# Router gates, expert weight split and a shared bias row in a two-FFN transformer block: eight cores, one sequence each

## The chip, the cores and the metric

The kernel runs on 8 cores of one Trainium2 chip. Each core takes one of the 8 sequences and the whole set of weights; the cores do not talk to each other. The metric is device time in microseconds of the slowest core. Engine names are those of the profile: PE (matrix engine, with PEld for its weight loads), DVE (vector), ACT (scalar), POOL (GpSimd), SP (the engine that issues most transfers).

## The reference, cut to what matters

```
x  = x + 0.5 * ffn(layernorm(x))        # FFN1
x  = x + attention(layernorm(x))        # second-order Taylor attention, untouched here
x  = x + 0.5 * ffn(layernorm(x))        # FFN2, same weights as FFN1

ffn(x):                                  # per sequence: 512 tokens, D=128, H=512, 8 experts
  probs = softmax(x @ gate_w.T + gate_b)
  dense_gate = probs where in the top 2 of 8, else 0        # 512 x 8
  h = relu(x @ w1[e] + b1[e]) ; y = h @ w2[e] + b2[e]       # all 8 experts are computed
  out = sum over e of dense_gate[:, e] * y[e]
```

## The kernel before, in words

Every product is made in three reduced-precision passes: each operand is split into a rounded part (`hi`, made by ACT) and the rest (`lo`, made by DVE or POOL), and PE computes hi·hi, hi·lo and lo·hi. `three` (L714) does that for the second product, `mm1` (L719) for the first. Tokens lie along the free axis, so a partition is a feature.

An FFN is a list of blocks (`ORDER`, L77). A block q is one expert e over either one half of the tokens (256 columns) or both (512 columns). FFN1 has blocks 0 to 12: expert 0 on each half, experts 1 to 3 on both halves at once, experts 4 to 7 on each half. FFN2 has blocks 13 to 25: experts 0 to 3 on each half, 4 to 6 on both, 7 on each half. Blocks are cut into units, 32 for each FFN. The PE loop (`ffn`, L955) runs over u: it issues `mm1(u)`, then what `misc` (L966) hangs on that u, then `mm2(u-3)`. The loops of ACT (L646), DVE (L1235) and POOL (L503) run over the same u. For a unit ACT makes the rounded relu (`round_h`, L544), DVE its rest (`split_h`, L1058). All engines work in program order and wait on semaphores; the order is written out by hand through tables that say in which u a step is issued.

Bias and layer norm by a trick: feature 127 of the normalised input is dropped and replaced by ones, so row 127 of `w1` can hold the bias. Since a normalised row sums to zero, row 127 of w1[e] has to be subtracted from rows 0 to 126. Before the change this is three steps for each expert: `spread_last` (L826) multiplies by a matrix with ones in its last row, so that PE writes row 127 to all partitions in PSUM; `shift_part` (L1176, DVE) subtracts that from the staged weights in SBUF; then `round_part` (L581, ACT) and `split_part` (L462 on POOL, L1182 on DVE) make hi and lo. The bias row itself is transposed by PE, rounded, split, and written into partition 127 of `w1h` and `w1l` by two transfers that ACT issues (`place_bias`, L554, L557). The very first `mm1` waits for both of them (`b1_placed`, L726).

The gate: for each route (FFN1 all tokens, FFN2 first half, FFN2 second half) PE makes logits, DVE picks the top two, PE transposes the gates (`transpose_gates`, L818) and ACT copies them to `gTs` (`copy_gT`, L570). Each of the 26 blocks then needs one row of gates on all 128 partitions: `gate_row` (L837, L847) is a matmul that selects row e and writes it to all partitions of the PSUM tile `Q`, and `copy_row` (L575, L579, ACT) copies it to one of three slots of `gate`. Rows are issued in unit `row_unit(q)` (L120), usually the block's last unit + 2. DVE applies it in `gate_y` (L1063, L1077) in unit `gate_unit(q)` (L125), the last unit + 4 as a rule, and POOL sums blocks (`add_gated`, L468). `Q` is one bank, so a row waits until ACT copied the row before.

SP issues all loads at the start in one list (L393 to L415): 16 weight parts of 256 KB, which alternate w1[e], w2[e] (parts 0, 1, 2, ...), and the small ones between them. It waits once in that list, at L400. After the loads SP only stores the result.

Before the first real matmul PE runs filler matmuls (`keep_busy`, L1008) that compute nothing.

Of the kernel before, what the change touches and what calls it, by code (L numbers as in the profile page):

```python
# [116 lines left out]
LATE_ROWS = {0: 7, 1: 8, FIRST_OF[FFN2] - 1: UNITS - 1, FIRST_OF[FFN2]: 4, FIRST_OF[FFN2] + 4: 13}  # L117


def row_unit(q):  # L120

    return LATE_ROWS.get(q, last_unit(q) + LAG - 1)

# [54 lines left out]
def macaron(nc, x_d, gamma_d, wq_d, wkv_d, wo_d, gw_d, gb_d, w1_d, b1_d, w2_d, b2_d, out_d):  # L178
    with ExitStack() as ctx:
# [48 lines left out]
        gTs = sb("gTs", [2 * E, T], F32R)  # L228
        pick = sb("pick", [2 * E, E, P], F32R)
# [68 lines left out]
        spread_full, last_row_ready = sem("spread_full"), sem("last_row_ready")  # L298
        w_shifted = [sem(f"w_shifted{e}") for e in range(E)]
# [5 lines left out]
        pick_ready, row_full, row_ready = sem("pick_ready"), sem("row_full"), sem("row_ready")  # L305
        ln_step, flat_ready, var_ready, rstd_ready, normed_ready = (
# [45 lines left out]
        def spread_of(e):  # L352
            return Q_bank if e < 5 else M
# [12 lines left out]

        def route_chunks(r):
            return slice(ROUTES[r][1], ROUTES[r][2])

        def rows_of(n):  # L370

            return slice(0, P - 1 if parts[n][0] == 1 else P)
# [4 lines left out]
        def _(sp):  # L377
# [18 lines left out]
            sp.dma_start(b1c[:, :], b1_d).then_inc(bias_loaded, 16)  # L396
            sp.dma_start(gwf[:, :], gw_d).then_inc(router_loaded, 16)
# [3 lines left out]
            sp.dma_start(gwf[P - 1:P, :], gb_d.unsqueeze(0)).then_inc(gb_loaded, 16)  # L401
            for e in (1, 2):
                load_part(2 * e)
                load_part(2 * e + 1)
            sp.dma_start(b2c[:, :], b2_d).then_inc(b2_loaded, 16)
            for e in (3, 4):
                load_part(2 * e)
                load_part(2 * e + 1)
# [12 lines left out]
        def _(pool):  # L421
# [4 lines left out]
            def constants():  # L426
# [25 lines left out]
            pool.memset(last_row[:, :], 1.0).then_inc(zeroed, 1)  # L452
            pool.wait_ge(zeroed, 2)
            pool.affine_select(out=last_row[:, :], in_=last_row[:, :], compare_op=ALU.is_ge, fill=0.0,
                               base=-(P - 1), pattern=[[0, P]], channel_multiplier=1).then_inc(last_row_ready, 1)
            pool.wait_ge(mhalf_ready, 1)
            inverse_deviation(LN1)
            inverse_deviation(LN1 + 1)
            for e in range(E):
# [43 lines left out]
            def ffn(f):  # L503
                for u in range(UNITS + LAG + 2):
# [17 lines left out]
                    if f == FFN1 and u == 27:  # L522
                        for n in range(PARTS):
# [5 lines left out]
            pool.wait_ge(ident_ready, 1)  # L529
            pool.tensor_tensor(pick[:, :, :], ident[0:2 * E, 0:E].unsqueeze(2).to_broadcast([2 * E, E, P]),  # L530
                               ident[0:2 * E, E:2 * E].unsqueeze(2).to_broadcast([2 * E, E, P]),
                               ALU.add).then_inc(pick_ready, 1)
# [10 lines left out]
        def _(act):  # L543
# [9 lines left out]

            def place_bias(n):  # L554

                act.wait_ge(b1_hi if n == 0 else b1_lo, 1)
                act.dma_start((w1h, w1l)[n][P - 1:P, :, :].rearrange("o e (k p) -> o (e k) p", k=KC).bitcast(F32),  # L557
                              b1r[:, n, :].bitcast(F32)).then_inc(b1_placed, 16)
# [11 lines left out]
            def copy_gT(r):  # L570
                act.wait_ge(gT_full, r + 1)
                c = route_chunks(r)
                act.activation(gTs[:, c.start * P:c.stop * P], M[0:2 * E, 0:(c.stop - c.start) * P], ACT.Copy).then_inc(gT_ready, 1)

            def copy_row(q):  # L575

                act.wait_ge(row_full, q + 1)
# [3 lines left out]
            def round_part(n):  # L581
                rows = rows_of(n)
                if parts[n][0] == 1:
                    act.wait_ge(w_shifted[parts[n][1]], 1)
                else:
                    act.wait_ge(w_loaded[n], 16)
                act.activation(part_hi[n][rows], stage[rows, n, :], ACT.Copy).then_inc(w_hi[n], 1)  # L587
# [58 lines left out]
            def ffn(f):  # L646
                for u in range(UNITS + LAG + 1):
# [65 lines left out]
        def _(pe):  # L713
# [5 lines left out]
            def mm1(v):  # L719
# [24 lines left out]
            def mm2(v):  # L744
# [661 lines left out]
```

## Time and profile before

| | us |
|---|---|
| time, median of 3 runs | 173.17 (171.88 to 175.12) |
| profiled execution, its time | 171.96 |
| profiled execution, span of the slowest core | 169.2 (other cores 165.6 to 169.1) |
| PE busy | 152.2 (90%) |
| DVE busy | 103.1 (61%) |
| ACT busy | 76.0 (45%) |
| POOL busy | 52.4 (31%) |

The span runs from the first to the last instruction of a core; the profiled time has 2.8 us more, which lie around it. Start times in the rows are counted from the start of the span. A matmul's duration includes its way through the engine, so what a matmul costs PE is read from the distance between starts. The granted clock (PEclk) is 1.00 at 2.4 GHz and 0.50 at 1.2 GHz.

### The profile page before, as it was taken

The page shows a single profiled execution, that of the slowest core. Times are in us where ns is not written, and L with a number is a line of the kernel's source. Part 1 is how long each engine was busy: PE and PEld are TensorE (multiplying, and loading weights), DVE is VectorE, ACT ScalarE, POOL GpSimd, SP SyncE. Part 2 cuts the span into 40 slices and gives each one's busy share as a digit, 9 for nine tenths or more (in the row PEclk, how much of TensorE's full clock was granted, in tenths as well). Part 3 has the DMA queues.
Part 4 walks back from the last instruction along what each step waited for, and adds up shares of the span by engine and source line. Part 5 has one row for each costly group of instructions (what it writes and reads, how often), then busy time and mean ns, then how long its engine had stood idle before and what let it go on. Part 6 is the DMA issues. An engine that isn't in the chain of part 4 may idle for free.

```text
span 169.1 us, 2944 instructions; the slowest of 8 cores (165.6 to 169.2 us)
## 1 busy us (share of the span) xinstructions
PE 152.2 (90%) x1061; PEld 124.0 (73%) x1061; DVE 103.1 (61%) x257; ACT 76.0 (45%) x159; POOL 52.4 (31%) x75
## 2 busy tenths in 40 slices
PE   7750899999999999988986999999997899999993
PEld 7530688667687899977974679689896788778792
DVE  1793269656768564594379472997696554565542
ACT  3051245576883574433663426343443344454420
POOL 2705255351817539031574001001111031033030
PEclk9997599999999999999999999999999999999999
DMA  4489950000000000000000000000000000000001
GB/s 127 113 211 241 291 152 2 0 0 0 2 0 4 0 2 0 4 0 0 0 4 0 4 0 0 6 0 0 6 0 0 0 0 4 0 0 0 0 0 62
DMA packets 7215, 5.22 MB, mean 31 GB/s; under 512 B 1122, under 2 KB 6178, under 8 KB 7202
## 3 DMA queue, kind: packets, MB, share of 16 engines
q1 hardware_dynamic: 7106, 5.01, 10.7%
q8 instruction: 8, 0.13, 0.3%
q14 instruction: 5, 0.04, 0.1%
q10 hardware_dynamic: 96, 0.03, 0.1%
HBM read 4.75 MB, written 0.26 MB: 30 GB/s over the span
## 4 chain that ended last, share of the span: by engine, by line
PE 72%; DVE 14%; issue 6%; ACT 3%; DMA 2%; SPq 1%; DVEq 0%; ACTq 0%
PE y L715 9%; PE y L717 7%; PE y L716 7%; PE z L736 6%; PE z L741 6%; PE z L737 6%; PE Q L847 4%; DVE hl L1060 3%; DMA b1c<-in_b 2%; PE DEN L741 2%; PE DEN L737 2%; PE DEN L736 2%; PE Q L835 2%; DVE xn L1108 2%; PE z L715 2%
## 5 line engine op out<-in xcount | busy, mean ns | idle before, releaser
L1060 DVE SCALAR_TENSOR_TENSOR hl<-z,hh 128x512 fp32r<-128x512 f32 x46 | 31.6, 689 | 28.4 <-ACT hh L547 28.1
L547 ACT ACTIVATE hh<-z 128x512 fp32r<-128x512 f32 x46 | 27.5, 598 | 43.0 <-PE z L741 42.0
L715 PE MATMUL y<-hh,w2h 128*128 128x256 f32 (+1 forms) x100 | 33.9, 339 | 0.0
L473 POOL TENSOR_TENSOR acc<-acc,gy 128x256 f32<-128x256 f32 (+1 forms) x18 | 16.7, 929 | 54.7 <-DVE gy L1077 54.7
L716 PE MATMUL y<-hl,w2h 128*128 128x256 f32 (+1 forms) x100 | 30.4, 304 | 0.0
L717 PE MATMUL y<-hh,w2l 128*128 128x256 f32 (+1 forms) x100 | 30.3, 303 | 0.0
L736 PE MATMUL z<-xTh,w1h 128*128 128x256 f32 (+1 forms) x76 | 23.9, 331 | 5.3 <-issue 5.3
L737 PE MATMUL z<-xTh,w1l 128*128 128x256 f32 (+1 forms) x76 | 22.4, 311 | 0.0
L715 PEld LDWEIGHTS y<-hh,w2h 128*128 128x128 f32 x100 | 18.8, 188 | 4.2 <-issue 1.7
L736 PEld LDWEIGHTS z<-xTh,w1h 128*128 128x128 f32 x76 | 14.8, 195 | 7.4 <-issue 6.5
L716 PEld LDWEIGHTS y<-hl,w2h 128*128 128x128 f32 x100 | 18.9, 189 | 1.1 <-issue 0.4
L1060 DVE SCALAR_TENSOR_TENSOR hl<-DEN,hh 128x512 fp32r<-128x512 f32 x18 | 12.4, 690 | 11.8 <-ACT hh L547 11.7
L717 PEld LDWEIGHTS y<-hh,w2l 128*128 128x128 f32 x100 | 18.8, 188 | 0.9
L741 PE MATMUL z<-xTl,w1h 128*128 128x256 f32 (+1 forms) x76 | 18.7, 311 | 0.0
L547 ACT ACTIVATE hh<-DEN 128x512 fp32r<-128x512 f32 x18 | 10.8, 599 | 15.7 <-PE DEN L741 15.7
L737 PEld LDWEIGHTS z<-xTh,w1l 128*128 128x128 f32 x76 | 14.9, 196 | 1.2 <-issue 0.5
L424 POOL TENSOR_TENSOR rstd<-var,mhalf 128x2 f32<-128x2 f32 x6 | 4.2, 700 | 35.7 <-DVE var L1099 29.4
L1077 DVE SCALAR_TENSOR_TENSOR gy<-y,b2c,gate 128x256 f32<-128x256 f32 (+1 forms) x21 | 11.4, 542 | 5.0 <-PE y L717 4.9
L741 PEld LDWEIGHTS z<-xTl,w1h 128*128 128x128 f32 x76 | 12.7, 196 | 0.7
L579 ACT ACTIVATE gate<-Q 128x256 f32<-128x256 f32 (+1 forms) x26 | 11.2, 430 | 3.7 <-PE Q L847 3.7
L465 POOL TENSOR_TENSOR w1l<-stage,w1h 127x512 fp32r<-127x512 f32 x7 | 9.4, 1353 | 10.7 <-ACT w1h L587 10.7
L847 PE MATMUL Q<-gTs,pick 16*128 16x256 f32 (+1 forms) x26 | 10.5, 405 | 1.5 <-ACT gate L579 1.5
(203 smaller groups left out, 268.6 us busy)
## 6 DMA issues: line engine op xcount, KB each, us to landing
stage<-in_w SPq DMA_DIRECT2D x16, 256.0 KB, 5.7
x<-in_x SPq DMA_DIRECT2D x2, 128.0 KB, 3.0
out<-x SPq DMA_DIRECT2D x2, 128.0 KB, 1.8
phq<-in_wkv SPq DMA_DIRECT2D x1, 128.0 KB, 5.5
phq<-in_wq SPq DMA_DIRECT2D x1, 64.0 KB, 5.3
wo<-in_wo SPq DMA_DIRECT2D x1, 64.0 KB, 5.0
b1c<-in_b SPq DMA_DIRECT2D x1, 16.0 KB, 3.6
gwf<-in_gw SPq DMA_DIRECT2D x1, 4.0 KB, 3.3
```

What stands on the lines that cost most here:

```text
L473: pool.tensor_tensor(acc[:, tokens(q)], acc[:, tokens(q)], gy[:, q % 2, 0:width(q)], ALU.add).then_inc(acc_done, 1)
L547: act.activation(hh[:, v % RING, :], z_of(v), ACT.Relu).then_inc(h_hi, 1)
L579: act.activation(gate[:, q % ROW_RING, 0:width(q)], Q_bank[:, 0:width(q)], ACT.Copy).then_inc(row_ready, 1)
L715: pe.matmul(out, a_hi, b_hi, start=start, stop=False)
L716: pe.matmul(out, a_hi, b_lo, start=False, stop=False)
L717: return pe.matmul(out, a_lo, b_hi, start=False, stop=stop)
L736: pe.matmul(out[:, cc * w:(cc + 1) * w], w1h[:, e, col], x_hi, start=(cc == 0), stop=False)
L737: pe.matmul(out[:, cc * w:(cc + 1) * w], w1l[:, e, col], x_hi, start=False, stop=False)
L741: mm = pe.matmul(out[:, cc * w:(cc + 1) * w], w1h[:, e, col], x_lo, start=False, stop=(cc == len(cols) - 1))
L847: pe.matmul(Q_bank[:, 0:width(q)], pick[:, ORDER[q][1], :], gTs[:, tokens(q)], start=True, stop=True).then_inc(row_full, 1)
L1060: dve.scalar_tensor_tensor(hl[:, v % RING, :], z_of(v), 0.0, hh[:, v % RING, :].bitcast(F32), ALU.max, ALU.subtract).then_inc(h_lo, 1)
L1077: dve.scalar_tensor_tensor(out, y_of(q), b2c[:, e:e + 1], gate[:, q % ROW_RING, 0:width(q)], ALU.add, ALU.mult).then_inc(gy_done, 1)
```

## The change

w1 is shifted in PSUM: one matmul with `less_last` (identity with its last row replaced by -1 in columns 0 to 126, and its last column zero) writes w1[e] minus its row 127 directly, and ACT and DVE read hi and lo from there, so `spread_last` and `shift_part` go. For expert 0, four small matmuls (`b1_col` times identity) put the bias row into the same PSUM tile ahead of that matmul, so its 128 rows are complete at once; the two bias transfers remain for experts 1 to 7 and are waited for at expert 1 (unit 4). DVE now makes the rest of all eight w1 parts, POOL that of all eight w2 parts. Loads are put in another order, with the bias second and without SP's wait. Six of 26 gate rows (blocks 0, 1, 13, 14, 17, 18) stay with PE and ACT. For the other 20 the gates are also transposed unsplit (`gTp`), SP stores them to a DRAM scratch and reads each row back, broadcast to 128 partitions, into its slot of `gate`; DVE waits for that transfer.

```diff
-LATE_ROWS = {0: 7, 1: 8, FIRST_OF[FFN2] - 1: UNITS - 1, FIRST_OF[FFN2]: 4, FIRST_OF[FFN2] + 4: 13}
+LATE_ROWS = {0: 7, 1: 8, FIRST_OF[FFN2]: 4, FIRST_OF[FFN2] + 4: 13}
+SELECTED = (0, 1, FIRST_OF[FFN2], FIRST_OF[FFN2] + 1, FIRST_OF[FFN2] + 4, FIRST_OF[FFN2] + 5)
+ROWS_FROM = (0, FIRST_OF[FFN2], FIRST_OF[FFN2] + 4, len(ORDER))
...
-HI_UNIT = {2: 0, 3: 0, 5: 1, 4: 2, 6: 5, 7: 6, 8: 8, 9: 9, 10: 11, 11: 12, 12: 13, 13: 14, 15: 15, 14: 16}
-SHIFT_UNIT = {2: 1, 3: 2, 4: 5, 5: 8, 6: 11, 7: 14}
-POOL_LO = {2: 0, 3: 1, 5: 2, 4: 3, 6: 6, 7: 7, 8: 9, 9: 10, 10: 12, 12: 14, 14: 16}
-DVE_LO = {1: 0, 11: 13, 13: 15, 15: 17}
+PROJECT_UNIT = {1: 1, 2: 2, 3: 4, 4: 6, 5: 9, 6: 12, 7: 15}
+HI_UNIT = {1: 1, 2: 2, 3: 3, 4: 3, 5: 4, 6: 5, 7: 6, 8: 7, 9: 9, 10: 10, 11: 12, 12: 13, 13: 14, 14: 16, 15: 17}
+POOL_LO = {1: 1, 3: 3, 5: 5, 7: 7, 9: 9, 11: 12, 13: 14, 15: 17}
...
+        def projected(e):
+            return y[:, 1, :] if e == 1 else Q_bank if e < 5 else M[:, :]
...
+            def gate_rows(r):
+                t = slice(ROUTES[r][1] * P, ROUTES[r][2] * P)
+                sp.wait_ge(gT_plain, r + 1)
+                sp.dma_start(gates_dr[:, t], gTp[QUAD:QUAD + E, t]).then_inc(gates_stored[r], 16)
+                sp.wait_ge(gates_stored[r], 16)
+                for q in range(ROWS_FROM[r], ROWS_FROM[r + 1]):
+                    if q not in SELECTED:
+                        e = ORDER[q][1]
+                        need(sp, gy_done, q - ROW_RING + 1)
+                        sp.dma_start(gate[:, q % ROW_RING, 0:width(q)],
+                                     gates_dr[e:e + 1, tokens(q)].to_broadcast([P, width(q)])
+                                     ).then_inc(row_loaded[q % ROW_RING], 16)
...
             sp.dma_start(x[:, chunks(0), :], xs[:, chunks(0), :]).then_inc(x_loaded[0], 16)
+            sp.dma_start(b1c[:, :], b1_d).then_inc(bias_loaded, 16)
             load_part(0)
             sp.dma_start(x[:, chunks(1), :], xs[:, chunks(1), :]).then_inc(x_loaded[1], 16)
...
+            sp.dma_start(b2c[:, :], b2_d).then_inc(b2_loaded, 16)
+            load_part(2)
             load_part(1)
-            sp.wait_ge(router_loaded, 16)
...
+            gate_rows(0)
+            gate_rows(1)
+            gate_rows(2)
             store(0)
...
+            def first_bias():
+                act.wait_ge(bias_loaded, 16)
+                act.wait_ge(b1_col_zeroed, 1)
+                act.activation(b1_col[:, :, P - 1], b1c[:, 0:KC], ACT.Copy).then_inc(b1_col_ready, 1)
...
             def copy_gT(r):
                 act.wait_ge(gT_full, r + 1)
                 c = route_chunks(r)
+                if r > 0:
+                    act.wait_ge(gates_stored[r - 1], 16)
+                act.activation(gTp[QUAD:QUAD + E, c.start * P:c.stop * P], M[QUAD:QUAD + E, 0:(c.stop - c.start) * P],
+                               ACT.Copy).then_inc(gT_plain, 1)
                 act.activation(gTs[:, c.start * P:c.stop * P], M[0:2 * E, 0:(c.stop - c.start) * P], ACT.Copy).then_inc(gT_ready, 1)
...
+            first_bias()
             round_bias()
             place_bias(0)
+            place_bias(1)
             round_part(0)
-            place_bias(1)
             round_xT(LN1)
             round_xT(LN1 + 1)
-            round_part(1)
...
                     pe.wait_ge(w_lo[2 * e], 1)
-                    if v == 0:
+                    if e == 1:
                         pe.wait_ge(b1_placed, 32)
...
                 for c in range(c0, c1):
+                    pe.matmul(M[QUAD:QUAD + E, (c - c0) * P:(c - c0 + 1) * P], gates[:, c, :], ident[:, :], start=True, stop=True)
...
-            def spread_last(e):
+            def project_weights(e):
                 if e == 0:
+                    pe.wait_ge(ident_ready, 1)
+                    pe.wait_ge(b1_col_ready, 1)
+                    for k in range(KC):
+                        pe.matmul(projected(0)[:, k * P:(k + 1) * P], b1_col[:, k, :], ident[:, :],
+                                  start=(k == 0), stop=False)
+                    pe.wait_ge(less_last_ready, 1)
+                elif e == 2:
+                    pe.wait_ge(w_lo[0], 1)
                 elif e == 5:
                     pe.wait_ge(gT_ready, 1)
+                elif e != 1:
+                    pe.wait_ge(w_lo[2 * (e - 1)], 1)
+                pe.wait_ge(w_loaded[2 * e], 16)
+                pe.matmul(projected(e), less_last[:, :], stage[:, 2 * e, :],
+                          start=(e != 0), stop=True).then_inc(w_projected[e], 1)
...
                 if q == 0:
-                    pe.wait_ge(w_shifted[4], 1)
+                    pe.wait_ge(w_lo[8], 1)
...
                 for q in range(len(ORDER)):
-                    if ffn_of(q) == f and row_unit(q) == u:
+                    if ffn_of(q) == f and row_unit(q) == u and q in SELECTED:
                         gate_row(q)
...
             pe.wait_ge(filler_ready, 1)
-            keep_busy(10)
+            keep_busy(6)
             pe.wait_ge(ident_ready, 1)
             transpose_bias()
-            keep_busy(4)
-            spread_last(0)
+            keep_busy(2)
+            project_weights(0)
             transpose_xn(LN1)
             transpose_xn(LN1 + 1)
-            spread_last(1)
             keep_busy(3)
...
-                dve.wait_ge(row_ready, q + 1)
+                if q in SELECTED:
+                    dve.wait_ge(row_ready, selected_before(q) + 1)
+                else:
+                    dve.wait_ge(row_loaded[q % ROW_RING], loads_of(q))
...
                     after_split(f, u)
+                    if f == FFN1:
+                        for e in range(1, E):
+                            if HI_UNIT[2 * e] == u:
+                                split_part(2 * e)
```

## Rows read from the trace of the kernel before

**Rows 1.** Busy time by stage: us, each engine's busy time, PEclk, DMA share, GB/s

```profile
11.70:17.10 5.40, 0.00 (x0) 0.00 (x0) 1.22 (x5) 1.15 (x2) 2.48 (x2) 0.85 0.89 240
17.10:20.00 2.90, 2.83 (x9) 2.12 (x9) 0.55 (x1) 1.11 (x2) 0.00 (x0) 0.50 0.87 233
20.00:24.30 4.30, 4.30 (x23) 3.29 (x21) 2.12 (x4) 1.69 (x3) 2.58 (x3) 0.73 0.83 240
24.30:28.00 3.70, 3.70 (x24) 3.09 (x24) 3.30 (x15) 1.86 (x5) 1.65 (x10) 1.00 0.02 5
...
54.00:71.00 17.00, 17.00 (x127) 15.57 (x126) 9.68 (x16) 8.71 (x19) 8.48 (x11) 1.00 0.00 1
...
132.00:145.00 13.00, 13.00 (x77) 10.70 (x76) 6.46 (x12) 5.53 (x11) 2.22 (x3) 1.00 0.00 1
```

**Rows 2.** The chain that ended last, in order of time: start, us, what

```profile
2.18 3.50 DMA b1c<-in_b
...
11.69 5.47 issue
...
44.26 0.86 PE M L835 x2
...
163.62 0.45 PE M L772 x4
```

**Rows 3.** Transfers by issue: size, median us from issue to landing

```profile
out<-x SPq DMA_DIRECT2D x2, 128.0 KB, 1.7
...
gwb<-in_gw SPq DMA_DIRECT2D x1, 4.0 KB, 2.9
...
w1h<-b1r ACTq DMA_DIRECT2D x1, 16.0 KB, 3.6
...
w1l<-b1r ACTq DMA_DIRECT2D x1, 16.0 KB, 7.9
```

**Rows 4.** Timeline of PE, FFN1, units of 256 columns: start, us, instruction

```profile
54.70 0.28 PE L736 MATMUL z<-xTh,w1h 128*128 128x256 f32 x1
...
55.49 0.38 PE L847 MATMUL Q<-gTs,pick 16*128 16x256 f32 x1
...
56.62 0.28 PE L736 MATMUL DEN<-xTh,w1h 128*128 128x256 f32 x1
...
58.02 0.28 PE L736 MATMUL z<-xTh,w1h 128*128 128x256 f32 x1
```

**Rows 5.** Timeline of PE, FFN2, units of 512 columns

```profile
143.70 0.39 PE L736 MATMUL z<-xTh,w1h 128*128 128x512 f32 x1
...
145.72 0.39 PE L736 MATMUL DEN<-xTh,w1h 128*128 128x512 f32 x1
...
147.12 0.40 PE L736 MATMUL z<-xTh,w1h 128*128 128x512 f32 x1
```

**Rows 6.** Timeline of PE, FFN1, unit 31 with two gate rows

```profile
77.04 0.40 PE L741 MATMUL z<-xTl,w1h 128*128 128x256 f32 x2
...
78.77 0.38 PE L715 MATMUL y<-hh,w2h 128*128 128x256 f32 x1
```

**Rows 7.** Timeline of PE: three places where it waits for DVE (idle before, releaser)

```profile
75.57 0.44 PE L792 MATMUL M<-ident,xa 128*128 128x128 f32 x2 [0.56 <-DVE xa L1108]
...
119.43 0.44 PE L792 MATMUL M<-ident,xn 128*128 128x128 f32 x2 [0.19 <-DVE xn L1108]
...
128.88 0.39 PE L822 MATMUL M<-ident,gates_hl 128*16 128x128 f32 x2 [0.91 <-DVE gates_hl L1173]
```

**Rows 8.** Groups by line: count, busy us, mean ns, idle before and its releaser

```profile
L1060 DVE SCALAR_TENSOR_TENSOR hl<-z,hh 128x512 fp32r<-128x512 f32 x46 | 31.6, 689 | 28.4 <-ACT hh L547 28.1
L547 ACT ACTIVATE hh<-z 128x512 fp32r<-128x512 f32 x46 | 27.5, 598 | 43.3 <-PE z L741 42.2 <-issue 1.0
...
L587 ACT ACTIVATE w1h<-stage 127x512 fp32r<-127x512 f32 x8 | 5.0, 624 | 3.5 <-DVE stage L1179 3.5
```

**Rows 9.** Timeline of PE: second product of unit 4, the first behind gate row 0

```profile
33.58 0.50 PE L715 MATMUL N<-hh,w2h 128*128 128x512 f32 x1
```

More of the change, by code:

```diff
@@ L116, with selected_before @@
 FIRST_UNITS = [min(v for v, (p, _) in enumerate(UNIT) if p == q) for q in range(len(ORDER))]
-LATE_ROWS = {0: 7, 1: 8, FIRST_OF[FFN2] - 1: UNITS - 1, FIRST_OF[FFN2]: 4, FIRST_OF[FFN2] + 4: 13}
+LATE_ROWS = {0: 7, 1: 8, FIRST_OF[FFN2]: 4, FIRST_OF[FFN2] + 4: 13}
+SELECTED = (0, 1, FIRST_OF[FFN2], FIRST_OF[FFN2] + 1, FIRST_OF[FFN2] + 4, FIRST_OF[FFN2] + 5)
+ROWS_FROM = (0, FIRST_OF[FFN2], FIRST_OF[FFN2] + 4, len(ORDER))
 def row_unit(q):
     return LATE_ROWS.get(q, last_unit(q) + LAG - 1)
+def selected_before(q):
+    return sum(p < q for p in SELECTED)
 def gate_unit(q):
@@ L228, in macaron @@
         gTs = sb("gTs", [2 * E, T], F32R)
+        gTp = sb("gTp", [QUAD + E, T])
+        gates_dr = nc.dram_tensor("gates_dr", (E, T), F32, kind="Internal").ap()
         pick = sb("pick", [2 * E, E, P], F32R)
@@ L305, in macaron @@
         pick_ready, row_full, row_ready = sem("pick_ready"), sem("row_full"), sem("row_ready")
+        gT_plain, gates_stored = sem("gT_plain"), [sem(f"gates_stored{r}") for r in range(len(ROUTES))]
+        row_loaded = [sem(f"row_loaded{n}") for n in range(ROW_RING)]
         ln_step, flat_ready, var_ready, rstd_ready, normed_ready = (
@@ L350, in z_of, with source_of @@
             return z_banks[Z_BANK[v]]
-        def spread_of(e):
-            return Q_bank if e < 5 else M
+        def projected(e):
+            return y[:, 1, :] if e == 1 else Q_bank if e < 5 else M[:, :]
+        def source_of(n):
+            return projected(parts[n][1]) if parts[n][0] == 1 else stage[:, n, :]
         def tokens(q):
@@ L365, in y_of, with loads_of @@
             return y_banks[Y_BANK[q]][:, 0:width(q)]
+        def loads_of(q):
+            return 16 * sum(p % ROW_RING == q % ROW_RING and p not in SELECTED for p in range(q + 1))
         def route_chunks(r):
@@ L370, in rows_of @@
         def rows_of(n):
-            return slice(0, P - 1 if parts[n][0] == 1 else P)
+            return slice(0, P - 1 if parts[n][0] == 1 and n > 0 else P)
         block = ctx.enter_context(nc.Block())
@@ L458, in _ @@
             inverse_deviation(LN1 + 1)
+            pool.tensor_tensor(pick[:, :, :], ident[0:2 * E, 0:E].unsqueeze(2).to_broadcast([2 * E, E, P]),
+                               ident[0:2 * E, E:2 * E].unsqueeze(2).to_broadcast([2 * E, E, P]),
+                               ALU.add).then_inc(pick_ready, 1)
             for e in range(E):
@@ L527, in ffn @@
                         pool.memset(denA, 0.0).then_inc(attn_cst, 1)
[L529 to L532, printed above, removed]
             ffn(FFN1)
@@ L583, in round_part @@
                 if parts[n][0] == 1:
-                    act.wait_ge(w_shifted[parts[n][1]], 1)
+                    act.wait_ge(w_projected[parts[n][1]], 1)
                 else:
                     act.wait_ge(w_loaded[n], 16)
-                act.activation(part_hi[n][rows], stage[rows, n, :], ACT.Copy).then_inc(w_hi[n], 1)
+                act.activation(part_hi[n][rows], source_of(n)[rows, :], ACT.Copy).then_inc(w_hi[n], 1)
             def scale_weights(step):
@@ L751, in mm2 @@
                     need(pe, gy_done, last_in(Y_BANK, q) + 1)
+                    if q == 1:
+                        pe.wait_ge(w_lo[2], 1)
                 for cc in range(T // w):
@@ L854, in centre_weights @@
                 pe.wait_ge(centre_ready, 1)
-                pe.wait_ge(w_shifted[E - 1], 1)
+                pe.wait_ge(w_lo[2 * (E - 1)], 1)
                 pe.wait_ge(gT_ready, 1)
@@ L864, in keys_values @@
                     pe.wait_ge(wkv_ready, 1)
-                    pe.wait_ge(row_ready, FIRST_OF[FFN2])
+                    pe.wait_ge(row_ready, selected_before(FIRST_OF[FFN2]))
                 else:
@@ L967, in misc @@
                 if f == FFN1:
-                    for e in range(2, E):
-                        if SHIFT_UNIT[e] - 1 == u:
-                            spread_last(e)
+                    for e in range(1, E):
+                        if PROJECT_UNIT[e] == u:
+                            project_weights(e)
                 for q in range(len(ORDER)):
-                    if ffn_of(q) == f and row_unit(q) == u:
+                    if ffn_of(q) == f and row_unit(q) == u and q in SELECTED:
                         gate_row(q)
@@ L1174, in gate_values @@
                                   ALU.subtract).then_inc(gates_ready, 1)
-            def shift_part(e):
-                dve.wait_ge(spread_full, e + 1)
-                dve.tensor_tensor(stage[0:P - 1, 2 * e, :], stage[0:P - 1, 2 * e, :], spread_of(e)[0:P - 1, :],
-                                  ALU.subtract).then_inc(w_shifted[e], 1)
             def split_part(n):
@@ L1184, in split_part @@
                 dve.wait_ge(w_hi[n], 1)
-                dve.tensor_tensor(part_lo[n][rows], stage[rows, n, :], part_hi[n][rows].bitcast(F32),
+                dve.tensor_tensor(part_lo[n][rows], source_of(n)[rows, :], part_hi[n][rows].bitcast(F32),
                                   ALU.subtract).then_inc(w_lo[n], 1)
@@ L1236, in ffn @@
                 for u in range(UNITS + LAG + 2):
-                    if f == FFN1:
-                        for e in range(2, E):
-                            if SHIFT_UNIT[e] == u:
-                                shift_part(e)
-                        for n in range(PARTS):
-                            if DVE_LO.get(n) == u:
-                                split_part(n)
                     for q in range(len(ORDER)):
@@ L1250, in ffn @@
                     after_split(f, u)
+                    if f == FFN1:
+                        for e in range(1, E):
+                            if HI_UNIT[2 * e] == u:
+                                split_part(2 * e)
             def before_split(f, u):
@@ L1336, in _ @@
             normed(LN1)
-            shift_part(0)
             normed(LN1 + 1)
@@ L1341, in _ @@
             split_xT(LN1 + 1)
-            shift_part(1)
             dve.wait_ge(router_loaded, 16)
```

48 lines of the change are left out of this document (22 added, 26 removed).

## The prediction, made before the change was run

> **What bounds the kernel now.** I read the busy time by stage first [rows 1]. Two kinds of stage stand out. From 54 to 71 us and from 132 to 145 us PE is busy all of the time and DVE and ACT only half of it: there an instruction that PE no longer issues is time saved. From 11.7 to 17.1 us PE does nothing at all, although the loads run. The chain says the same from the other side [rows 2]: its longest single piece is 5.47 us of "issue" from 11.69 us, a wait that the profile can't put down to an engine. In the code the first `mm1` waits there for the two bias transfers, and the second of them, `w1l<-b1r`, took 7.9 us to land against 3.6 us for the first [rows 3]. The clock pays too: 0.85 on average over the idle 5.4 us, then 0.50 for 2.9 us and 0.73 over 4.3 us [rows 1]. That is 5.2 us of work at 1.2 GHz, so 2.6 us lost. From there on it is 1.00 in the stages shown. The change touches both kinds of stage.
>
> **Part 1: 20 gate rows leave PE and ACT.** What a row costs PE is read from distances between starts. A unit of 256 columns with a row takes 54.70 to 56.62, 1.92 us; the next, without one, 56.62 to 58.02, 1.40 us [rows 4]. A row of 256 columns thus costs 0.52 us, though its own duration is 0.38. With 512 columns it is 2.02 against 1.40, so 0.62 us [rows 5]. Removed are blocks 2 to 12 (three of 512 columns, eight of 256) in FFN1 and 15, 16, 19 to 25 (three of 512, six of 256) in FFN2.
>
> FFN1: blocks 2 to 4 give 3 x 0.62 = 1.86 us, blocks 5 to 9 give 5 x 0.52 = 2.6 us. Blocks 11 and 12 stand together in unit 31, where the second waits for ACT's copy of the first: the last pass of `mm1` starts at 77.04 and leaves PE free at about 77.27, the second product starts at 78.77, so 1.5 us go [rows 6]. Block 10 (unit 29) I cost at nothing: behind it, at 75.57, PE waits for DVE's layer norm already, and what is saved ahead of that wait lengthens it [rows 7]. FFN1: 6.0 us.
>
> FFN2: blocks 15 and 16 lie ahead of two more waits for DVE, at 119.43 and 128.88 [rows 7], so nothing. Blocks 19, 20, 24 and 25 give 4 x 0.52, blocks 21 to 23 give 3 x 0.62: 3.9 us.
>
> Added on PE: plain transposes of the gates, two passes for each chunk of 128 tokens, 8 in route 0 and 4 each in routes 1 and 2. Four such passes (L772) take 0.45 us [rows 2]. The 0.45 of routes 1 and 2 stand on the path (PE waits for the gates in front of the second): minus 0.9, so FFN2 gives 3.0 us. ACT's extra copies, 0.6 us or less each [rows 8], have a unit or more before the gate row that needs them, and ACT is rid of 20 row copies.
>
> The transfers that replace the rows must be hidden. SP has nothing else to do by then. The store of 16 KB and a broadcast load of 128 or 256 KB are not in this trace; the nearest rows are 1.7 us for 128 KB to DRAM and 2.9 us for a 4 KB broadcast from one DRAM row; the far end is 7.9 us in the loaded queue [rows 3]. I take 2.5 and 3.3 us, since the queues are empty (DMA share 0.00 after the loads [rows 1]): 5.8 us. Block 2 has five units and the wait of unit 7 (part 2) between the gates' copy (unit 6) and its `gate_y` (unit 11), some 10 us. The tightest is block 19: gates copied late in unit 12, used in unit 17, 5 x 1.4 = 7 us, so about 1 us to spare. Every later load is issued when the block three places earlier is done, six units of 1.4 = 8.4 us ahead. So I cost the transfers at nothing. If both took 7.9 us, block 2 would be some 6 us late and block 19 some 9 us.
>
> **Part 2: the start.** The first `mm1` no longer waits for the bias transfers. What is late next is expert 0's own weights. The bias lands at 5.7 us now [rows 2]; two places earlier in the list, 4.8. Then PE transposes it (0.3), runs 4 filler passes, 8 passes of 128 columns for the bias row and 2 of 512 for the shift (0.86 [rows 2]). At 0.11 us a pass this ends at 7.3, at half clock at 9.4. ACT (0.62) and DVE (0.69 [rows 8]) follow with hand-offs: 8.8 to 10.9 us. I take 11.0, the slow end, as PE starts cold and has fewer fillers. Against 17.16 (11.69 + 5.47) that is 6.2 us, and with no long idle time the 2.6 us of cold clock come back too: 8.8 us.
>
> But the change puts new waits on PE, which works in order. `project_weights(3)` in unit 4 waits for `w_lo[4]`, which DVE makes behind `split_h(3)`. From the end of `mm1(3)` that is 0.2 us until ACT starts (a last pass takes 0.40 [rows 6], of which 0.23 are its slot), 0.60, then 0.69 and 0.69 on DVE [rows 8]: 2.2 us, of which `mm2(0)` and `mm1(4)` (1.4) cover all but 0.8. DVE also has the routing steps in these units (it is busy 3.30 of 3.70 us there [rows 1]); I add another 0.8. `project_weights(4)` in unit 6 waits for `w_lo[6]` the same way: 0.9. `gate_row(0)` in unit 7 waits for `w_lo[8]`, made behind `split_h(7)` of that very unit, with no work between: 2.2 us plus ACT's `round_part(8)` (0.62) ahead of `round_h(7)`: 2.8. Behind each waiting matmul stands the next `mm2`, and all of ACT and DVE behind that. Together 5.3 us. Further, the 8 plain passes of route 0 (0.9), and `project_weights(1)`, formerly done in the idle time ahead of unit 0, is now in line (0.86). So the second product of unit 4, at 33.58 now [rows 9], is earlier by 8.8 - 5.3 - 0.9 - 0.9 = 1.7 us in effect: most of what the start gains is given back to these waits. Bounds for this part: 7.0 if the waits are hidden, below zero (-1) if the clock stays low longer or DVE is later.
>
> DVE loses eight `shift_part` and POOL three splits; both are off the path after unit 8, so nothing.
>
> **The sum.** 1.7 + 6.0 + 3.0 = 10.7 us. The profiled execution took 171.96 us (span 169.2), so 161.3; from the median of 173.17 it would be 162.5. I forecast 162.0.
>
> **Rivals.**
>
> *The clock falls in the new wait of unit 7.* For: PE lost its clock in the idle time from 11.7 us [rows 1]. Against: 0.85 over 5.4 us means that only the last 1.6 us were at half clock, so PE had then been idle for 3.8 us, and I expect 2.8; the three waits in [rows 7], up to 0.91 us, cost no clock. Price as before: 2.6 us, so 164.6. Chance 0.12.
> The Trainium skill speaks for this rival (TensorE: Matmul & The Clock Gate, section "Loop structure matters more than you think"): a loop that makes the matmuls wait between bursts lets the engine go cold. By that rule alone, the time is this rival's.
>
> *The new waits cost little.* ACT and DVE have less other work than before (no row copies, no `shift_part`), and blocks 10, 15, 16 pay their 0.52 too. With 1.5 us of waits in place of 5.3: 162.0 - 3.8 - 1.5 = 156.7. Against it: the order of the instructions, by which `gate_row(0)` can't be earlier than two DVE passes after `mm1(7)`. Chance 0.13.
>
> *The bias wait only moves.* `mm1(4)` now waits for both bias transfers (experts 1 to 7). It comes at 11.0 + 2.8 (four `mm1`) + 1.7 (two shifts) + 0.7 (`mm2(0)`) = 16.2 at the earliest, as the logits stand in between as well. The second is issued about 2 us after the bias has landed, by 6.8, and is there at 14.7 if it takes its 7.9 us: 1.5 us to spare. The loads are issued more densely than before; if it lands at 19, the time is up to 162.0 + 2.8 = 164.8. Chance 0.07.
>
> *Late rows: slower than before.* A row load is given 8.4 us by the ring of three slots. If a broadcast of one DRAM row to 128 partitions on eight cores takes L us, three blocks last L instead of 8.4, and each row of 256 columns costs (L - 8.4) / 3. The gain of 10.7 us is gone when 14 such rows cost 0.76 each, at L = 10.7; at L = 12 they cost 16.8 in all, so 179. For it: 7.9 us has been seen in the loaded queue. Against: 2.9 us for the one broadcast shown [rows 3], and empty queues. Chance 0.04.
>
> **How the numbers follow.** The forecast has 0.64, the others 0.12, 0.13, 0.07 and 0.04. 157.0 to 167.0 takes in the first three rivals but for the far side of the second, the bounds of the start, and the 1.2 us between profiled execution and median; it leaves out the late rows. About 2% (3.5 us) can be told from no change. Faster by more than that is every case but late rows and a start with everything against it: 0.92; within 2%: 0.05; slower: 0.03.
>
> **What would show it.** Right: the first `mm1` at 10 to 12 us and no clock of 0.50 behind it; PE idle for nearly 3 us ahead of gate row 0, released by DVE's split; units without a row 1.40 us throughout; the wait at 75.57 and the one at 119.43 longer by some 0.5 us; row loads in 2 to 4 us, and no `gate_y` that waits for a transfer. Wrong: `gate_y` waiting for `gate<-gates_dr`; `mm1(4)` waiting for the bias; or the time between unit 0 and unit 8 no longer than before, which would mean that the new waits are not there.

## The result and the profile after

163.91 us, the median of 5 runs (162.39 to 164.35), against 173.17 in 5 runs of the kernel before on the same chip: a ratio of 0.952, interval 0.943 to 0.961. The change makes the kernel some 8 to 9 us faster (7 to 10 by the interval). Times here are medians of all runs, and ratios leave out slow runs, in which the cores of one die or both ran longer at a lower clock. The forecast was 162.0; the profiled execution took 163.91 with a span of 162.2, so 1.7 us lie around the span, where it was 2.8.

The first view to read is that of the cores, since the time is that of the slowest.

```profile
core 2: 157.5 us, clock 0.986
...
core 4: 162.2 us, clock 0.966
core 5: 157.4 us, clock 1.000
core 6: 159.1 us, clock 0.989
```

Core 5 never lost TensorE's clock and is 4.8 us shorter than core 4, which did. All that follows has to be read twice, on an undisturbed core and on the one that sets the time. From the page of the slowest core, the first line and the two on the row loads:

```profile
PE 144.9 (89%) x1053; PEld 121.1 (75%) x1053; DVE 99.2 (61%) x252; ACT 70.6 (44%) x143; POOL 47.9 (30%) x73
...
gate<-gates_dr SPq DMA_DIRECT2D x14, 128.0 KB, 2.9
gate<-gates_dr SPq DMA_DIRECT2D x6, 256.0 KB, 3.2
```

The transfers that replace gate rows land in 2.9 and 3.2 us, where 3.3 was forecast, and the list of DVE's waits has no line that names them.

Next the start, on the timeline of core 4 (start, us, engine, instruction; in brackets the idle time before it and what released it):

```profile
8.43 1.88 POOL L494 TENSOR_TENSOR pick<-ident 16x1024 fp32r<-16x1024 f32 x1
8.50 2.16 DVE L1168 TENSOR_SCALAR xn<-x,mv,rstd 128x127 f32<-128x127 f32 x2 [0.16 <-POOL rstd L457]
8.66 0.60 ACT L631 ACTIVATE w1h<-Q 128x512 fp32r<-128x512 f32 x1 [4.10 <-DVE b1r L1386]
...
10.58 0.68 DVE L1239 TENSOR_TENSOR w1l<-Q,w1h 128x512 fp32r<-128x512 f32 x1
...
10.72 0.44 PE L838 MATMUL N<-ident,xn 128*128 128x128 f32 x2 [1.89 <-DVE xn L1168]
...
11.79 0.56 PE L780 MATMUL z<-xTh,w1h 128*128 128x256 f32 x1
...
21.27 1.12 PE L890 MATMUL Q<-stage,less_last 128*128 128x512 f32 x2 [1.07 <-DVE w1l L1239]
...
25.81 1.13 PE L890 MATMUL Q<-stage,less_last 128*128 128x512 f32 x2 [0.61 <-DVE w1l L1239]
...
29.45 0.40 PE L785 MATMUL z<-xTl,w1h 128*128 128x512 f32 x1
29.59 0.57 ACT L631 ACTIVATE w1h<-Q 127x512 fp32r<-127x512 f32 x1
30.06 0.57 ACT L581 ACTIVATE hh<-z 128x512 fp32r<-128x512 f32 x1
30.66 0.69 DVE L1115 SCALAR_TENSOR_TENSOR hl<-z,hh 128x512 fp32r<-128x512 f32 x1 [4.11 <-ACT hh L581]
31.33 0.68 DVE L1239 TENSOR_TENSOR w1l<-Q,w1h 127x512 fp32r<-127x512 f32 x1
32.07 0.58 PE L903 MATMUL Q<-gTs,pick 16*128 16x256 f32 x1 [2.22 <-DVE w1l L1239]
32.57 0.80 PE L759 MATMUL N<-hh,w2h 128*128 128x512 f32 x1
33.17 0.63 PE L760 MATMUL N<-hl,w2h 128*128 128x512 f32 x1
```

The first `mm1` starts at 11.79 where it stood at 17.16 [rows 2], and the idle piece of 5.47 us is gone. The three waits that the prediction named are there: 1.07 us in unit 4, 0.61 in unit 6, 2.22 in unit 7, 3.9 in all. The last can be read step by step: ACT's round, its relu, DVE's split and DVE's `w1l` follow each other from 29.59 to 32.01, and PE stands until they are done. A fourth wait the prediction had not named: 1.89 us ahead of the second transposes of `xn`, since DVE's pair of `xn` took 2.16 us beside POOL's `pick`. The same pair for the first half of the tokens took 0.58.

Behind gate row 0 the slots of the passes tell the clock: the second product's first pass takes 0.80 us on core 4, 0.50 in [rows 9]. The busy time by stage, cores 4 and 5 (columns as in [rows 1]):

```profile
core 4: us, PE busy (x) PEld busy (x) DVE busy (x) ACT busy (x) POOL busy (x), PEclk, DMA share, GB/s
...
28.00:32.00 4.00, 1.84 (x13) 1.33 (x11) 1.34 (x3) 2.13 (x4) 0.00 (x0) 0.98 0.09 18
32.00:36.00 4.00, 3.93 (x9) 2.45 (x9) 0.50 (x2) 0.84 (x2) 0.00 (x0) 0.50 0.43 100
36.00:40.00 4.00, 4.00 (x11) 2.85 (x11) 1.58 (x3) 2.34 (x7) 1.28 (x1) 0.67 0.29 82
```

```profile
core 5: us, PE busy (x) PEld busy (x) DVE busy (x) ACT busy (x) POOL busy (x), PEclk, DMA share, GB/s
...
28.00:32.00 4.00, 1.78 (x8) 1.23 (x7) 1.83 (x4) 1.18 (x3) 0.00 (x0) 1.00 0.24 70
32.00:36.00 4.00, 4.00 (x16) 2.77 (x16) 1.77 (x3) 3.11 (x7) 1.27 (x1) 1.00 0.46 112
```

Core 4 was granted 0.50 of the clock, its level of 1.2 GHz, in the whole of 32 to 36 us, and did 9 matmuls there; core 5, with the very same wait of 2.22 us, kept 1.00 and did 16. From the second product of unit 4 to the `centre` matmul of unit 18 it is 21.27 us on core 4 and 18.57 on core 5: 2.7 us lost. Core 2 fell as well (0.78, then 0.80, 1.5 us lost), the other six did not. Cores 0, 4 and 6 ran part of 8 to 16 us at half clock too, and reach the second product of unit 4 1.7 to 2.0 us later than core 5.

Further on there is no such difference between cores. The waits ahead of the layer norms and gates that the prediction would see lengthen, on core 5 (engine, tile and line, releaser: us, times, longest):

```profile
PE M L868 <- DVE gates_hl L1233: 1.4, 1, 1.4
PE M L838 <- DVE xa L1168: 1.2, 1, 1.2
PE M L838 <- DVE xn L1168: 0.6, 1, 0.6
```

They stood at 0.91, 0.56 and 0.19 [rows 7]: each is longer by about the one gate row (0.52) that is no longer issued ahead of it.

One sign that the prediction named did not come: units without a row were to take 1.40 us throughout. With 256 columns they now take 1.36, as the first passes of two units in a row on core 5 show:

```profile
56.04 0.28 PE L780 MATMUL DEN<-xTh,w1h 128*128 128x256 f32 x1
...
57.40 0.28 PE L780 MATMUL z<-xTh,w1h 128*128 128x256 f32 x1
```

### The profile page after: what moved, and what is told of

It reads as the page before. It is cut to its first block, busy times and chain, and to the rows that moved or that the text cites. A ratio compares the mean times of both kernels' runs of the same rounds, so it can differ in the third digit from the quotient of the medians.

```text
span 162.2 us, 2895 instructions; the slowest of 8 cores (157.3 to 162.2 us)
## 1 busy us (share of the span) xinstructions
PE 144.9 (89%) x1053; PEld 121.1 (75%) x1053; DVE 99.2 (61%) x252; ACT 70.6 (44%) x143; POOL 47.9 (30%) x73
## 4 chain that ended last, share of the span: by engine, by line
PE 72%; DVE 15%; ACT 4%; issue 3%; DMA 3%; SPq 1%; POOL 0%; DVEq 0%; ACTq 0%
PE y L759 7%; PE y L760 7%; PE y L761 7%; PE z L780 6%; PE z L785 6%; PE z L781 6%; DVE hl L1115 3%; DMA x<-in_x 3%; PE DEN L785 2%; PE DEN L780 2%; PE DEN L781 2%; ACT hh L581 2%; PE z L759 2%; DVE xn L1168 2%; PE M L890 2%
## 5 line engine op out<-in xcount | busy, mean ns | idle before, releaser
L759 PE MATMUL y<-hh,w2h 128*128 128x256 f32 (+1 forms) x100 | 32.7, 327 | 0.0
L780 PE MATMUL z<-xTh,w1h 128*128 128x256 f32 (+1 forms) x76 | 23.2, 322 | 0.0
L503 POOL TENSOR_TENSOR w2l<-stage,w2h 128x512 fp32r<-128x512 f32 x8 | 10.3, 1283 | 22.4 <-ACT w2h L631 22.4
L1137 DVE SCALAR_TENSOR_TENSOR gy<-y,b2c,gate 128x256 f32<-128x256 f32 (+1 forms) x21 | 11.4, 542 | 3.0 <-PE y L761 2.8
L780 PE MATMUL DEN<-xTh,w1h 128*128 128x256 f32 (+1 forms) x28 | 8.9, 334 | 0.0
L781 PE MATMUL DEN<-xTh,w1l 128*128 128x256 f32 (+1 forms) x28 | 8.5, 320 | 0.0
```

The costliest lines, as they stand in the source:

```text
L503: pool.tensor_tensor(part_lo[n][rows], stage[rows, n, :], part_hi[n][rows].bitcast(F32), ALU.subtract).then_inc(w_lo[n], 1)
L759: pe.matmul(out, a_hi, b_hi, start=start, stop=False)
L780: pe.matmul(out[:, cc * w:(cc + 1) * w], w1h[:, e, col], x_hi, start=(cc == 0), stop=False)
L781: pe.matmul(out[:, cc * w:(cc + 1) * w], w1l[:, e, col], x_hi, start=False, stop=False)
L1137: dve.scalar_tensor_tensor(out, y_of(q), b2c[:, e:e + 1], gate[:, q % ROW_RING, 0:width(q)], ALU.add, ALU.mult).then_inc(gy_done, 1)
```

## The experiments

Two theories were set against each other. By the first, the time is the sum of the prediction (rows 9.0 us, start 1.7 us) and what differs from it is the size of the waits. By the second, the wait of unit 7 costs TensorE its clock on some core, and the slowest core pays 2.7 us for it. Ratios are against the kernel before on the same chip. "Undisturbed" is a core whose granted clock stayed at 1.00 up to the end of FFN1.

**Each part alone.** The first kernel is the one before with only the row transfers (and the plain transposes that they need).

```diff
+SELECTED = (0, 1, FIRST_OF[FFN2], FIRST_OF[FFN2] + 1, FIRST_OF[FFN2] + 4, FIRST_OF[FFN2] + 5)
...
+            gate_rows(0)
+            gate_rows(1)
+            gate_rows(2)
...
-                dve.wait_ge(row_ready, q + 1)
+                if q in SELECTED:
+                    dve.wait_ge(row_ready, selected_before(q) + 1)
+                else:
+                    dve.wait_ge(row_loaded[q % ROW_RING], loads_of(q))
```

> The kernel before with the row transfers alone: 20 gate rows by DRAM, plain transposes, same six rows kept; weights, loads, bias and start as before. Theory (rows 6.0 us in FFN1 and 3.0 in FFN2, less about 0.9 for the plain passes of route 0): about 8 to 9 us off 173, so 164 to 165, ratio 0.95. The idle 5.5 us ahead of unit 0 and the clock of 0.50 behind it stay. Rival (the rows were hidden, the gain is the start's): 171 or more.

Measured: 165.39 us, ratio 0.950 (0.936 to 0.964), so 7.8 us gained. On an undisturbed core, the distance from the second product of unit 4 to the first product of the keys and values, which PE issues behind FFN1's last `mm1`, falls from 46.0 to 39.97 us, so FFN1 gives 6.0; that from the first `mm1` of FFN2 to the end falls from 65.14 to 62.50, so FFN2 gives 2.6. A unit of 256 columns without a row takes 1.41 us here, as before. The start is as it was, with its cold clock on six of eight cores.

The second kernel is the one after with all 26 rows left on PE and ACT.

```diff
-SELECTED = (0, 1, FIRST_OF[FFN2], FIRST_OF[FFN2] + 1, FIRST_OF[FFN2] + 4, FIRST_OF[FFN2] + 5)
+SELECTED = tuple(range(len(ORDER)))
...
-            gate_rows(0)
-            gate_rows(1)
-            gate_rows(2)
...
-                for c in range(c0, c1):
-                    pe.matmul(M[QUAD:QUAD + E, (c - c0) * P:(c - c0 + 1) * P], gates[:, c, :], ident[:, :], start=True, stop=True)
```

> The changed kernel with all 26 gate rows back on PE and ACT, no plain transposes and no row transfers: the weights, the bias and the start alone. Theory (8.8 us gained at the start, 5.3 given back to the new waits of units 4, 6 and 7, 0.9 to a shift now in line): about 2 to 3 us off 173, so 170 to 171, ratio 0.985. Rival (the start gives its whole 6 to 8 us and the rows little): 166 or less, ratio 0.96.

Measured: 169.63 us, ratio 0.984 (0.977 to 0.991), so 3.6 us (about 2 to 4) from the weights, the bias and the start. They do not come from the start alone: a unit of 256 columns takes 1.36 us without a row and 1.88 with one, where it was 1.40 and 1.92. Here the clock fell behind unit 7 on all eight cores. On core 5, by stage:

```profile
core 5: us, PE busy (x) PEld busy (x) DVE busy (x) ACT busy (x) POOL busy (x), PEclk, DMA share, GB/s
24.00:28.00 4.00, 2.48 (x15) 1.56 (x13) 1.12 (x4) 1.66 (x3) 0.01 (x1) 1.00 0.02 3
28.00:32.00 4.00, 3.44 (x9) 2.15 (x10) 1.07 (x3) 1.10 (x3) 0.00 (x0) 0.69 0.00 0
32.00:36.00 4.00, 4.00 (x13) 2.48 (x13) 1.69 (x3) 2.32 (x7) 1.28 (x1) 0.88 0.00 0
```

Its wait in unit 7 was 2.07 us, ended at 28.56, and the passes of `mm1` after it take 0.63 us instead of 0.39 until 32.7. The row transfers are not what brings the clock down: there are none here.

**The wait of unit 7, filled and moved.** The third kernel fills the three waits with matmuls that compute nothing (4, 2 and 9 of them, ahead of the step that waits).

```diff
+FILL = {4: 4, 6: 2, 7: 9}
...
+                if f == FFN1 and u in FILL:
+                    for _ in range(FILL[u]):
+                        pe.matmul(N[:, 0:P], filler[:, :], filler[:, :], start=True, stop=True)
```

> The changed kernel with filler matmuls put into the waits of units 4, 6 and 7 (4, 2 and 9 of them, 0.9, 0.4 and 2.0 us at 2.4 GHz), into a PSUM bank that is free there. Nothing is taken off the path. Theory (the clock that falls behind the wait of unit 7 on some cores makes the slowest core): no core at 0.50 behind unit 7, spans of all cores within 157 to 160, time about 160 to 161. Rival (the clock falls for another reason, or its fall is not what makes the slowest core): 163 to 165, as the changed kernel.

The fourth issues the rows of blocks 0 and 1 one unit later, so that a whole unit of products lies between `split_h(7)` and the row that waits for `w_lo[8]`.

```diff
-LATE_ROWS = {0: 7, 1: 8, FIRST_OF[FFN2]: 4, FIRST_OF[FFN2] + 4: 13}
+LATE_ROWS = {0: 8, 1: 9, FIRST_OF[FFN2]: 4, FIRST_OF[FFN2] + 4: 13}
```

> The changed kernel with gate rows 0 and 1 issued one unit later (8 and 9 in place of 7 and 8), so that the second product of unit 4 and the first of unit 8 stand ahead of the wait. Theory: 1.4 of the 2.2 us of PE idle in front of gate row 0 go, and the clock stays up on all cores: slowest span 157 to 159, time 160 to 161. Rival (the wait only moves one unit on, since DVE is late there by itself): PE idle about 2 us in unit 8, time as the changed kernel, 163 to 165.

Filled: 162.43 us, ratio 0.942 (0.933 to 0.950). Moved: 159.52 us, ratio 0.927 (0.919 to 0.934). In both, the granted clock behind unit 7 is 1.00 on all eight cores. In the fourth the wait of unit 7 has become one of 0.8 us in unit 8, on all eight cores. Its core 4 by stage:

```profile
28.00:32.00 4.00, 3.18 (x14) 2.18 (x13) 2.43 (x5) 2.74 (x7) 0.00 (x0) 1.00 0.23 70
...
36.00:40.00 4.00, 4.00 (x17) 2.93 (x16) 3.04 (x5) 2.90 (x7) 2.17 (x2) 1.00 0.32 83
```

The filled kernel spends the same time in another form and its median is still 1.5 us lower, though the two intervals overlap. It lies between the 160 to 161 that was expected and the 163 to 165 of the rival, so its time alone does not decide. The core that sets it (core 1, 160.2 us) was at half clock at the start, from 9.7 to 16.5 us. The moved one gains 4.4, as 1.4 us of the wait itself go too; its interval lies wholly below that of the kernel after. The core that sets the time there (core 6, 159.2) was cold from 10.0 to 16.9 us. Over the profiled cores of all kernels that leave the wait of unit 7 at 2.1 to 2.2 us (the one after, the second of this section and the next three below), the clock fell behind it on 21 of 40. In the three where it is filled or moved (the two here and the last below) it fell there on none of 24.

**POOL's `pick`, moved.** The matrix that selects gate rows is built by POOL in unit 1 instead of beside DVE's second `xn`.

```diff
-            pool.tensor_tensor(pick[:, :, :], ident[0:2 * E, 0:E].unsqueeze(2).to_broadcast([2 * E, E, P]),
...
+                        if u == 1:
+                            pool.tensor_tensor(pick[:, :, :], ident[0:2 * E, 0:E].unsqueeze(2).to_broadcast([2 * E, E, P]),
```

> The changed kernel with POOL's 1.9 us operation that builds pick moved from the layer norm of the start to POOL's unit 1. Theory (DVE's two xn operations take 2.16 us instead of 0.6 because that POOL operation runs beside them): xn 0.6 us, PE's wait of 1.9 us ahead of the second transposes down to some 0.4, first real matmul about 1.5 us earlier (at 9 to 10 us), time 162 to 163. Rival (the two operations are slow for another reason, a load landing late): xn 2.1 us as now, first real matmul at 11 to 12 us, time as the changed kernel, 163 to 165.

Measured: 160.9 us, ratio 0.934 (0.928 to 0.940). Timeline of its core 0:

```profile
7.97 0.60 DVE L1169 TENSOR_SCALAR xn<-x,mv,rstd 128x127 f32<-128x127 f32 x2 [0.16 <-POOL rstd L457]
...
8.63 0.44 PE L839 MATMUL N<-ident,xn 128*128 128x128 f32 x2 [0.33 <-DVE xn L1169]
...
9.50 0.39 PE L781 MATMUL z<-xTh,w1h 128*128 128x256 f32 x1
```

DVE's pair takes 0.60 us instead of 2.16, PE waits 0.33 instead of 1.89, and the first `mm1` starts at 9.5. No core is cold at 8 to 16 us. Four of eight still fall behind unit 7, and core 2 fell at 19.0 us already, behind a wait of 1.91 us in unit 4. Expected were 162 to 163. On undisturbed cores the span is only about 1 us shorter than after (155.7 to 156.7 against 157.3 to 157.7), as part of the earlier start goes into the waits behind it; the rest of the 3 us is the slowest core's, which is no longer cold at the start.

**Are the row loads hidden, and by how much?** One slot for gate rows instead of three, so that a load can start only when the block before is done.

```diff
-RING, ROW_RING, SPREAD_RING = 5, 3, 3
+RING, ROW_RING, SPREAD_RING = 5, 1, 3
```

> The changed kernel with one slot for gate rows in place of three, so that a row load is issued only when the block before it is done, about 2.8 us ahead of need in place of 8.4. Theory (the transfers cost nothing since three slots hide them; a load takes 2.9 to 3.2 us plus its issue): every row of 256 columns is late by 0.5 to 1 us, and the selected rows wait for the block before as well; 8 to 15 us slower than the changed kernel, 172 to 178, with DVE waiting for gate<-gates_dr. Rival (DVE has enough slack for late rows; the slots don't matter): within 2 us of the changed kernel, 163 to 166.

Measured: 174.01 us, ratio 1.009 (1.003 to 1.014): the whole gain is gone. DVE's waits on its core 4:

```profile
DVE gy L1137 <- PE y L761: 7.9, 5, 2.1
DVE gy L1137 <- DMA gate<-gates_dr: 7.6, 6, 2.6
DVE gy L1137 <- issue: 5.1, 2, 2.9
```

The loads take nearly what they took after (3.0 and 3.5 us against 2.9 and 3.2), but now DVE waits for them. The spans, 165.2 to 170.6, are about 8 us above those after. Not all of it is the transfers': the six rows that PE and ACT make have to wait for the one slot too, and every core loses its clock once more, seven at 79 to 84 us and one at 129. But the transfers are not free in themselves; three slots hide them.

**The three rows that were costed at nothing.** Blocks 10, 15 and 16 go back to PE and ACT.

```diff
-SELECTED = (0, 1, FIRST_OF[FFN2], FIRST_OF[FFN2] + 1, FIRST_OF[FFN2] + 4, FIRST_OF[FFN2] + 5)
+SELECTED = (0, 1, 10, FIRST_OF[FFN2], FIRST_OF[FFN2] + 1, 15, 16, FIRST_OF[FFN2] + 4, FIRST_OF[FFN2] + 5)
```

> The changed kernel with gate rows 10, 15 and 16 back on PE and ACT. Theory (these three lie ahead of waits for DVE and cost nothing): the waits at the transposes of xa, of xn and of the gates of route 2 are shorter by about 0.5 us each in place of it, and the stretches from the first of them on keep their length within 0.3 us; time as the changed kernel. Rival (a row costs its 0.52 us wherever it stands): 1.6 us slower, 165 to 166.

Measured: 163.69 us, ratio 0.952 (0.948 to 0.956), the same as after. The waits on an undisturbed core:

```profile
PE M L868 <- DVE gates_hl L1233: 1.0, 1, 1.0
PE M L838 <- DVE xa L1168: 0.6, 1, 0.6
PE M L838 <- DVE xn L1168: 0.2, 1, 0.2
```

They are back at the values of [rows 7], each shorter by the 0.4 to 0.6 us that its row now takes. Three rows more on PE cost nothing.

**Both improvements together.** The later rows and the later `pick`; theory: the gains add up.

> The changed kernel with gate rows 0 and 1 one unit later (as in the run before that did this, 159.5 us) and pick built later. Theory: the two gains add up, about 1.5 us below 159.5: 157 to 159, all cores at 2.4 GHz from 16 us on. Rival (an earlier start only makes the waits of units 4 and 6 longer, as DVE and ACT set the pace there): 159 to 160.

Measured: 159.73 us, ratio 0.928 (0.922 to 0.933): no better than the later rows alone, so the gains don't add up in the time. This is what the rival forecast (159 to 160). On seven cores they add up in part: their spans are 154.2 to 155.3, about 1 us below the undisturbed cores of the kernel with later rows (156.0 to 156.2), as the wait of unit 4 has grown from 1.06 to 1.3 to 1.6 us. The eighth is at 158.4, and its waits on PE say why:

```profile
PE y L891 <- DMA stage<-in_w: 2.5, 1, 2.5
PE Q L891 <- DVE w1l L1240: 1.9, 1, 1.9
PE Q L904 <- DVE w1l L1240: 0.8, 1, 0.8
```

On that core w1 of expert 1 landed at 12.63 us, on the other seven at 7.96 to 10.20. PE came to it at 10.2 us, where it came at 11.4 to 14.5 in the kernel after, so an earlier start no longer covers a late load. The clock fell behind this and the wait of 1.9 us that followed (0.78, then 0.80, from 20 to 28 us). What sets the time is once more one core that loses its clock, now for a late load. The two versions, 159.5 and 159.7, are the best measured; both beat the kernel before by 7% and the one after by over 2%.

## Why the prediction came close, and where it failed

The forecast was 162.0, from a sum that gave 161.3 for the profiled execution; the measured 163.9 is made up of other sizes. Three things gave more than forecast. What lies behind unit 7 gave 0.6 us more. The start gave 0.5 more on an undisturbed core: the second product of unit 4 moved from 33.58 to 30.55, but 0.86 of this is a shift that now comes later, so 2.2 against 1.7. And 1.1 us less lie around the span; why is not shown. The slowest core then loses 2.0 us to the cold clock at the start and 2.7 to the clock behind unit 7: 161.3 - 0.6 - 0.5 - 1.1 + 2.0 + 2.7 = 163.8. That the forecast was only 1.9 us off is in part luck, as 4.7 us of lost clock that it put at nothing stand against 2.2 us that it did not count either. The rival in which the clock falls in unit 7, at 164.6, was nearer.

*The gate rows (part 1)* held. Forecast 6.0 for FFN1 and 3.0 for FFN2; measured with rows alone 6.0 and 2.6. In the kernel after it is 6.6 (46.0 to 40.24, with one more shift of 0.86 in between) and 3.0 (65.14 to 62.11). The 1.0 us more goes with the units of 1.36 us, which are there with all rows on PE and not there with the row transfers alone. So it belongs to the other part of the change; what shortens the units, no run shows. That rows in front of a wait for DVE are worth nothing is shown by the kernel with three of them put back. That the transfers cost nothing is shown from both sides: DVE waits for none with three slots, and for 7.6 us of them with one. The rival of the late rows fell with that, at 2.9 and 3.2 us a load. `mm1(4)` waits for no bias: that rival did not come either.

*The start (part 2)* was right in its direction and wrong in two of its terms. The new waits are where they were put, but measured 3.9 us instead of 5.3; the order of the steps was right, and each was 0.3 to 0.6 us shorter than forecast. So the rival by which they cost little had part of the truth, 1.4 of its 3.8 us. The first `mm1` came at 11.3 to 11.8 us on most cores, near the forecast 11.0, but for a reason that the sum does not hold. It took expert 0's weights as the limit and chose the slow end for a cold PE. The limit was DVE: its `xn` took 2.16 us beside POOL's `pick`, and `w1l` stood behind that in DVE's order. With `pick` moved, the first `mm1` starts at 9.5. In the kernel before POOL made `pick` from 6.34 to 8.22 us; it stretched a pair of `xn` there too, to 1.93 us, but far ahead of a first `mm1` at 17.16. With the start shortened it stood in the way.

The Trainium skill states that DVE, in its modes that use two ports, and GpSimd contend for one shared pair of SBUF ports, and that the one that issues first has it for the whole instruction while the other is blocked (SBUF — State Buffer, section "Who interferes with whom"). The trace agrees: `pick`, issued at 8.43, ends at 10.31, and the pair of `xn`, issued at 8.50, ends at 10.66. In which mode `xn` ran no run shows.

*The step that failed* is "with no long idle time the 2.6 us of cold clock come back too", and with it "no clock of 0.50" behind the first `mm1`. It was true of four cores; three were cold at 8 to 16 us, two lost the clock behind unit 7, and core 4 did both. The rival that had this mechanism was given 0.12. Its place was right and so was its price, 2.6 us against 2.7 on core 4. The argument against it was not: PE had been idle 3.8 us before the clock fell in the kernel before, so 2.8 us should do no harm. In the kernel after, PE's longest idle time there is 2.22 us, and it fell all the same on some cores. The 3.8 us were read on core 0 alone, and two other cores of that same trace spoke against them. Core 7 of the kernel before, whose clock fell at 11.75 us behind idle times of 1.30 and 1.54 us:

```profile
8.94 0.44 PE L792 MATMUL N<-ident,xn 128*128 128x128 f32 x2 [1.30 <-DVE xn L1108]
10.92 1.29 PE L835 MATMUL Q<-stage,last_row 128*128 128x512 f32 x2 [1.54 <-DMA stage<-in_w]
...
11.70:14.40 2.70, 1.79 (x7) 1.21 (x6) 1.10 (x4) 1.15 (x2) 0.72 (x1) 0.51 0.91 251
```

Core 6, which kept 1.00 through 3.59 us of idle time ahead of its first `mm1`:

```profile
15.26 0.36 PE L736 MATMUL z<-xTh,w1h 128*128 128x256 f32 x1 [3.59 <-issue]
```

And the chance was set as for one core, where the slowest of eight decides: 21 of 40 profiled cores fell at such a wait, and in each of the five executions at least two. That it is this wait that costs the clock is shown by the kernels with the wait filled or moved, in which no core fell there.

The Trainium skill shows a loop in which every matmul stands behind a long wait for a transfer as one that lets PE go cold (TensorE: Matmul & The Clock Gate, section "Loop structure matters more than you think"); the prediction put this more widely, as any wait between bursts. The trace agrees on cores 2 and 4, where the wait was one of 2.2 us for DVE, and not on the six that kept their clock beside the same wait.

The gain of the start alone is then best told so. On a core of the kernel before that never lost its clock, the second product of unit 4 starts at 30.0 us; on such a core after, at 30.55. All 3.9 us that the first `mm1` gains there (15.26 to 11.34) went back into waits and steps now in line. What the start has to gain in the time is the clock of the slowest core. In the profiled execution that core is 1.0 us earlier there than the slowest was before (33.58 to 32.57) and has lost 2.7 us again by unit 18; that its work ends 7.0 us earlier is owed to what stands behind, rows above all.

Left open: why of eight cores with the same program and the same wait of 2.2 us some fall and some don't. No run bears on that. What shortens the units of 256 columns to 1.36 us is open too. Whether the load that came late in the last kernel can be brought forward was not tried either.

## What to carry to other kernels

Where a wait is removed, list what else ran under its cover: here a harmless POOL step and three short dependencies came onto the path, and the largest further gain (4.4 us) came from moving two gate rows by one unit. On several cores, price a rare event by the chance that any one core meets it, look for a counterexample on every core before an argument is built on one, and read the undisturbed and the slowest core separately before explaining a time. A row that one engine makes for all partitions can be left to broadcast transfers, if enough slots are open to cover the load, and it gains only where the engine has no wait behind it.

## What the runs showed of the hardware

- The granted clock fell to 0.50 behind a wait of 2.1 to 2.2 us with two shorter ones ahead of it, on 21 of 40 profiled cores, and on none of 24 where that wait was 0.8 us or less. In the kernel before it fell on one core behind idle times of 1.30 and 1.54 us, and held on another through 3.59.
- Two DVE steps on 128x127 elements took 2.16 us together beside a POOL step of 1.88, and 0.58 to 0.60 without.
- A broadcast of one DRAM row to 128 partitions took 2.9 us for 128 KB and 3.2 us for 256 KB (medians of 14 and 6 on the slowest core), with eight cores doing so.
